# Attention with 32 heads: where the lower query half's exponentials are added up

### What is the reference?

```python
q = (x @ Wq.T + bq).reshape(b, l, h, hd).transpose(0, 2, 1, 3)
k = (x @ Wk.T + bk).reshape(b, l, h, hd).transpose(0, 2, 1, 3)
v = (x @ Wv.T + bv).reshape(b, l, h, hd).transpose(0, 2, 1, 3)
scores = jnp.einsum('bhqd,bhkd->bhqk', q, k) / math.sqrt(hd)
scores = jnp.where(jnp.tril(jnp.ones((l, l), bool)), scores, -jnp.inf)
att = jax.nn.softmax(scores, axis=-1)
out = jnp.einsum('bhqk,bhkd->bhqd', att, v)
```

### What does the change do?

VectorE adds the lower half's four tiles of exponentials in three additions into a new tile `low_total`. They stand in VectorE's program after items 1, 3 and 5 of the next group's rows. `sum_low` then has two parts: `low_total` for columns 128 to 511, and the first tile itself for columns 0 to 127. `added`, POOL's running sum of the upper half, has one buffer where it had two; its first addition of a group now waits for the upper half's product of the group before, and for the three VectorE additions.

```diff
+    LOW_ADDS = CT - 1
+    LOW_AT = (1, 3, 5)
...
-        added = [sb(f"added{i}", [P, HG, BANK]) for i in range(2)]
+        added = sb("added", [P, HG, BANK])
+        low_total = sb("low_total", [P, HG, BANK])
...
-                total, off = added[t % 2], offset(k)
+                total, off = added, offset(k)
...
-                    if t > 1:
-                        pool.wait_ge(sum_done, sums_upto["sum", t - 2, 1])
+                    if t > 0:
+                        pool.wait_ge(sum_done, sums_upto["sum", t - 1, 1])
+                        pool.wait_ge(low_added, LOW_ADDS * t)
...
+            def add_low(t, i):
+
+                k = LONG + 1 + i
+                if i == 0:
+                    if t > 0:
+                        dve.wait_ge(sum_done, sums_upto["sum", t - 1, 0])
+                else:
+                    dve.wait_ge(low_added, LOW_ADDS * t + i)
+                dve.wait_ge(masked, masked_upto(t, k))
+                cols = slice(offset(k), BANK)
+                so_far = prob[:, buffer_of(t, LONG), :, cols] if i == 0 else low_total[:, :, cols]
+                nc.vector.tensor_tensor(low_total[:, :, cols], so_far, prob[:, buffer_of(t, k), :, cols], ALU.add).then_inc(low_added, 1)
+
             for t in range(NG):
-                for use in strewn(t):
+                for n, use in enumerate(strewn(t)):
...
+                    if t > 0 and n in LOW_AT:
+                        add_low(t - 1, LOW_AT.index(n))
+                for i, n in enumerate(LOW_AT):
+                    if t > 0 and n >= len(strewn(t)):
+                        add_low(t - 1, i)
+            for i in range(LOW_ADDS):
+                add_low(NG - 1, i)
...
-                pe.wait_ge(masked, masked_upto(t, NSTEP - 1))
-                for k in range(LONG, NSTEP):
-                    off = offset(k)
+                pe.wait_ge(masked, masked_upto(t, LONG))
+                pe.wait_ge(low_added, LOW_ADDS * (t + 1))
+                for total, cols in ((low_total[:], slice(P, BANK)), (prob[:, buffer_of(t, LONG)], slice(0, P))):
                     for h in range(HG):
-                        last = nc.tensor.matmul(bank_of(use)[h * HD:(h + 1) * HD, off:], ones[:], prob[:, buffer_of(t, k), h, off:], start=k == LONG, stop=k == NSTEP - 1)
+                        last = nc.tensor.matmul(bank_of(use)[h * HD:(h + 1) * HD, cols], ones[:], total[:, h, cols], start=cols.start > 0, stop=cols.start == 0)
```

More of the change, by code:

```diff
@@ L943, in attend @@
         added_up, sum_done, sum_copied = sem("added_up"), sem("sum_done"), sem("sum_copied")
+        low_added = sem("low_added")
         att_stored = [sem(f"att_stored{i}") for i in range(QC)]
@@ L1249, in sum_high @@
                 for h in range(HG):
-                    nc.tensor.matmul(bank_of(use)[h * HD:(h + 1) * HD, :], ones[:], added[t % 2][:, h], start=True, stop=False)
+                    nc.tensor.matmul(bank_of(use)[h * HD:(h + 1) * HD, :], ones[:], added[:, h], start=True, stop=False)
                 for k in range(ADDS + 1, LONG):
```

### Where does the old version spend its time?

One profiled execution on the slowest core, in us unless ns is written; L12 is line 12 of the kernel. 1 busy time (PEld: TensorE's weight loads), 2 busy tenths in 40 slices (PEclk: granted clock), 3 DMA queues, 4 the chain that ended last, 5 costly groups with the idle time before them and its releaser, 6 DMA issues. The chain is left out here.

```text
span 2972.8 us, 42529 instructions
## 1 busy us (share of the span) xinstructions
PE 2809.0 (94%) x16692; PEld 2017.9 (68%) x16692; DVE 1477.6 (50%) x3069; ACT 1050.1 (35%) x1446; POOL 1282.0 (43%) x672
## 2 busy tenths in 40 slices
PE   4999999999999999799999999999999968999998
PEld 2888888888888888555555555555555536888886
DVE  4232223222312222366666666666666626777775
ACT  1322321131213111255555555555555541212121
POOL 2322332242225111367777777777777741212110
PEclk8999999999999999799999999999999988999998
DMA  7444343333336544445455545555545235454541
GB/s 245 168 165 165 136 180 130 114 139 145 135 140 192 185 171 164 122 103 117 118 118 119 116 112 118 115 117 119 117 115 118 73 119 159 129 169 128 168 126 61
DMA packets 153999, 404.91 MB, mean 136 GB/s; under 512 B 21820, under 2 KB 57076, under 8 KB 152776
## 3 DMA queue, kind: packets, MB, share of 16 engines
q1 hardware_dynamic: 123480, 292.05, 28.9%
q10 hardware_dynamic: 30320, 110.15, 16.6%
HBM read 270.41 MB, written 131.20 MB: 135 GB/s over the span
## 5 line engine op out<-in xcount | busy, mean ns | idle before, releaser
L1087 ACT ACTIVATE prob<-ps_s 128x1024 f32<-128x1024 f32 (+3 forms) x768 | 598.5, 812 | 474.2 <-PE ps_s L1206 393.3
L787 PE MATMUL ps_u<-h_hi,w_hi 128*128 128x512 f32 x1536 | 611.9, 398 | 2.0 <-POOL h_lo L555 2.0
L787 PE MATMUL ps_u<-h_lo,w_hi 128*128 128x512 f32 x1536 | 600.7, 391 | 0.0
L787 PE MATMUL ps_u<-h_hi,w_lo 128*128 128x512 f32 x1536 | 599.5, 390 | 0.0
L1043 POOL TENSOR_TENSOR added<-added,prob 128x2048 f32<-128x2048 f32 (+1 forms) x128 | 550.0, 4297 | 10.7 <-ACT prob L1087 10.5
L549 POOL TENSOR_TENSOR w_lo<-w_raw,w_hi 128x1024 fp32r<-128x1024 f32 x93 | 222.7, 2395 | 473.0 <-ACT w_hi L617 473.0
L678 DVE SCALAR_TENSOR_TENSOR qk_lo<-ps_u,bias_col,qk_hi 128x512 fp32r<-128x512 f32 x128 | 96.0, 750 | 578.9 <-ACT qk_hi L593 578.9
L1130 DVE TENSOR_REDUCE part_high<-ps_r 128x1 f32<-128x512 f32 x496 | 329.9, 686 | 85.7 <-PE ps_r L1176 77.8
L1126 DVE CUSTOM_DVE_ANT_0 ps_r<-ps_r,row_mask 128x384 f32<-128x384 f32 (+1 forms) x500 | 309.1, 632 | 81.1 <-PE ps_r L1176 69.2
L1176 PE MATMUL ps_r<-k_st,q_st 96*128 96x512 f32 (+1 forms) x1008 | 323.3, 374 | 18.8 <-DMA v_sb<-v_tok 9.0
L787 PEld LDWEIGHTS ps_u<-h_lo,w_hi 128*128 128x128 f32 x1536 | 288.7, 188 | 61.9
(11 more groups left out here) (193 smaller groups left out, 3417.3 us busy)
## 6 DMA issues: line engine op xcount, KB each, us to landing
w_raw<-w_cols SPq DMA_DIRECT2D x72, 512.0 KB, 6.3
qk_split<-qk_hi SPq DMA_DIRECT2D x64, 512.0 KB, 2.6
qk_split<-qk_lo SPq DMA_DIRECT2D x64, 512.0 KB, 4.0
q_st<-qk_split ACTq DMA_DIRECT2D x60, 512.0 KB, 7.6
k_st<-qk_split ACTq DMA_DIRECT2D x60, 512.0 KB, 13.7
xn<-in_L_attn_x SPq DMA_DIRECT2D x8, 2048.0 KB, 12.8
v_tok<-v_out SPq DMA_DIRECT2D x32, 512.0 KB, 4.4
wm<-in_L_wmod SPq DMA_DIRECT2D x8, 2048.0 KB, 8.0
```

Source lines behind the costliest of these rows:

```text
L787: last = nc.tensor.matmul(ps_u[u % 2][:], w[:, m, k], h[:, k, tok], start=k == 0 and j == 0, stop=k == KT - 1 and j == 2)
L1087: nc.scalar.activation(prob[:, buffer_of(t, k), 2 * pair:2 * pair + 2, off:], ps_s[pair][:, :, off:], ACT.Exp, scale=SCALE).then_inc(exp_d ...
```

### What were the times without the change?

| what | value |
|---|---|
| profiled execution, own time | 2975.39 us |
| its span | 2972.8 us |
| PE busy | 2809.0 us (94%) |
| DVE busy | 1477.6 us (50%) |
| ACT busy | 1050.1 us (35%) |
| POOL busy | 1282.0 us (43%) |
| 1800 to 1860 us: PE, DVE, ACT, POOL busy | 57.68, 40.67, 34.21, 46.27 us |
| granted clock there | 1.00 |

### What did the forecast say?

It took TensorE as the bound in the attention stage: 1.3 us gained against 2.2 us of ring stall, net 0.9 us a group, 28 us over 31 groups, rounded to 25. Predicted 2998 us, range 2955 to 3020.

### Faster or slower?

The kernel now needs 0.8% more time.

The changed kernel takes 2997.19 us (median of 4 runs, 2995.07 to 3002.87) against 2973.59 us before; the ratio is 1.008, with a 95% interval of 1.0067 to 1.0093. The predicted time was 2998 us.

A forecast was written before the change was run, and what follows sets the result against it.

The forecast's parts named there:

- TensorE sets the pace, so its gains and waits count in full: Attention stage: TensorE busy about 57 of every 60 us; gains and row-ring waits count fully, once for each of 32 groups.
- The shorter product saves 1.3 us a group: Lower half's product with ones on TensorE: 2.18 us falls to about 0.87, some 41 us gained in all.
- The additions take about 1.7, 1.2 and 0.6 us and are not lengthened by POOL: VectorE additions of 1536, 1024 and 512 elements: 3.5 us a group, not lengthened, as POOL is idle then.
- The sixth row item's matmul moves by about 1.0 us: Row ring: this matmul needs the third item's bank, so it moves from 1832.12 to about 1833.1.
- The upper half's product moves by 2.2 us, net loss 0.9 us a group: Row ring: product needs the fifth item's bank, moves from 1833.37 to about 1835.6; TensorE loses 2.2 us, gains 1.3.
- 28 us over 31 groups, rounded to 25 for an earlier start of the work that follows: Whole kernel: net loss of 0.9 us a group, 28 us in all, cut to 25 for following work starting earlier.
- POOL starts 2.5 us later and it costs nothing: POOL's first addition of a group starts some 2.5 us later; its later idle time takes that up.
- The way to the other side: Later TensorE waits in the group shrink, keeping 41 us but for a third of the stall: about 2950 us; faster 0.25.

### Why was the prediction right, and where its terms were off?

The main cause of the slowdown: VectorE's three additions stand between its reads of a ring of three banks. TensorE fills these banks with the raw rows of the maxima (the row items) and with the softmax's sums, and it sets the pace. It waits for the banks 1.94 us longer in a usual group, more than the 1.30 us that the shorter product saves it. With the first two of the same additions moved three row items later and the third one item later, the kernel took 2938.03 us, against 2997.19 for the change as made and about 2974 before. With additions of 8 elements at the changed kernel's places, all waits kept, it took 2935.74 us. So the work taken off TensorE is worth about 36 us net, and the place of the additions turned that into a loss of 24. The prediction had this mechanism, the banks and the engine; that its total came within 1 us is luck, as the net loss of a group was 0.64 us where it said 0.9.

Point by point:

- *TensorE sets the pace, so its gains and waits count in full.* Right. The interval of a group went from a median of 36.72 to 37.38 us, and 1.94 less 1.30 is 0.64.
- *The shorter product saves 1.3 us a group.* Right: 2.18 us became 0.88.
- *The additions take about 1.7, 1.2 and 0.6 us and are not lengthened by POOL.* Right: 1.75, 1.23 and 0.68 us, all in the stretch of 8.1 us in which POOL is idle (the third was forecast 0.08 us too short). The Trainium skill, "VectorE: DVE Perf Modes", in the section on the TRN2 errata, gives (N + 151) / 0.96 ns for an fp32 addition of N elements, an estimate of 1.76, 1.22 and 0.69 us; by that formula the trace agrees. The Trainium skill, "SBUF — State Buffer", in "Who interferes with whom", says that a VectorE instruction with two SBUF inputs contends with a GpSimd one that reads SBUF; the traces agree in the one place where the two overlap. In a usual group they never do, but in the last group the first addition runs beside POOL's masks. There it took 2.09 us in the changed kernel and 2.68 us with the additions moved later, in place of 1.75. That is once in 32 groups, too little to bear on the result.
- *The sixth row item's matmul moves by about 1.0 us.* Right: 0.92 us behind the fifth before, 1.92 after.
- *The upper half's product moves by 2.2 us, net loss 0.9 us a group.* Right in kind, mis-sized: it moved by 1.94 and the net is 0.64. The step that was off is the sum by durations. VectorE's instructions start about 0.08 us before the one ahead has ended: the 1.75 us addition is followed 1.67 us after its start, the 1.22 us one 1.14 us after, and the 0.68 us read of the fifth item 0.60 us after.
- *28 us over 31 groups, rounded to 25 for an earlier start of the work that follows.* The total came out at 23.6 us, and no run shows the reason given for the rounding. In the profiled executions the 30 intervals between the upper half's products are 20.1 us longer together, and the spans differ by 20.5. The net of 0.64 us gives 19 us of this. The prediction did not have the rest: in three groups of the changed kernel the product and what follows it up to the next row item take 4.53 to 4.67 us in place of 3.18, 4.2 us in all, and the granted clock is 0.57 or 0.58 over the 4 us that begin 1 us before each of these products. Before had one odd interval of 39.04 where 36.7 is usual, which works the other way.
- *POOL starts 2.5 us later and it costs nothing.* Right: its idle time went from 5.7 to 8.1 us, so it starts 2.4 us later. With the one buffer alone the kernel took 2974.68 us against 2974.42, and with the additions moved later POOL starts later still and the kernel is faster by 59 us.
- *The way to the other side, that TensorE's later waits for ScalarE and VectorE shrink by as much as the stall; then about 2950 us.* It did not happen. Behind the upper half's product the same 3.18 us pass to the next row item as before, and the waits of the score matmuls for ScalarE's exponentials were 104.0 us in the attention stage before and are 102.0 us. The forecast's own terms, 41 us gained less a third of a 2.2 us stall in 31 groups, give about 2955 us and not 2950; the third had no row behind it.

### What carries over to other kernels?

Work that is moved to an engine with idle time is not free if that engine also empties a small ring for the engine that sets the pace. Lay the moved work against the ring: with three banks, the use three places later waits for each read, so a long instruction has to stand where the pacing engine needs no further bank for a while, here the 3.18 us from the upper half's product, which follows the seventh row item, to the next row item. The same three additions cost 24 us in one place and gave 36 us up to three items later, so the place should be chosen from the timeline and tried at more than one position.

### What was not expected of the hardware?

A stall on TensorE can cost more than its own length: here 1.94 us of waiting for banks was followed, in some groups, by 1.4 to 1.7 us lost to a lower clock. With the additions kept and the old, longer product put back, the kernel took 3065.26 us where 3037 were expected: in the group looked at, behind two waits of about 0.85 us on TensorE, the granted clock fell to 0.74 to 0.83 over 8 us, and the upper half's product with what follows it took 4.87 us in place of 3.18. Of the 30 groups in which a row item follows the product it was so in 17, and these come to 28 us. In the changed kernel, with the same waits, it was so in 3 of 30; one of them, in a stretch of 4 us with the granted clock ahead of the last two columns:

```profile
1540.00:1544.00 4.00, 3.03 (x14) 1.20 (x18) 3.77 (x8) 1.84 (x2) 0.00 (x0) 0.71 0.17 66
```

So the same stall can pass without it: the others of these groups kept 1.00 there in both kernels, and what decides it stays open. The Trainium skill, "TensorE: Matmul & The Clock Gate", in the part on the HAM clock gate, says that a block which watches how busy TensorE has been lets through only some of its clock pulses; the traces agree in that each of these drops stands right behind the stall.
